# Token weights earlier, the mix's kernels transposed by DMA, and the mix's first and last groups moved into the neighbouring stages

## The diff under test

- The token weights of layer 1 (`TokenWeights`) and the broadcast load of their bias are made in `load_x`; SP no longer waits for that bias in `similarity`.
- `neighbours`: each `match_replace` is followed by the product of the row before; in layer 3 the first row's degree products come ahead of the last projection's subtraction.
- The remainders of the normalised graph (`an_l`) are made by DVE for rows 0 and 2 and by POOL for rows 1 and 3, in both propagations; before, POOL made 0 and 1.
- Two more batches are projected ahead, at the start of the last propagation.
- `kept` and `sim` of layer 0 lie in the mix's arrays `xT0` and `tl`. Both are dead late in the first propagation; there, in the steps 66 to 69, ACT and DVE split the four batches of group 0 into `tl`, and SP transposes them into `xT0` (`MixHead`).
- In the mix the weights are split in SBUF (ACT `k_hi`, DVE `k_lo`, both in the array `dd` read as float16) and transposed as eight 128 x 128 blocks by one DMA (`kT_in`).
- ACT's exponential and POOL's mask come ahead of the squares. The pipeline's depth is 1, not 2: normalisation, squares and sums of the last group move into `similarity` of layer 3 (`LastGroup`); `early` covers the batches from 8 on and stands right behind the last group's split, and the first eight batches' norms are made late.

```diff
-                    sp.dma_start(tokens.b1b[:], tokens.b1.partition_broadcast(P)).then_inc(b1_in, 16)
-                    sp.wait_ge(b1_in, 16)
...
+                        sp.dma_start(tokens.b1b[:], tokens.b1.partition_broadcast(P)).then_inc(b1_in, 16)
...
-                    for i in range(C):
-                        scaled_rows(i)
-                    for i in range(C // 2, C):
+
+                    def rest(i):
                         dve.wait_ge(an_hi, i + 1)
                         nc.vector.tensor_tensor(an_l[:, i, :], sim[:, i, :], an_h[:, i, :], ALU.subtract).then_inc(an_lo, 1)
+                    scaled_rows(0)
+                    scaled_rows(1)
+                    rest(0)
+                    scaled_rows(2)
+                    scaled_rows(3)
+                    rest(2)
...
+                if last:
+                    head = 6 * R
+                    last.moments(dve, range(0, 2))
+                    units(R, False)
+                    last.moments(dve, range(2, G))
+                    for base in range(2 * R, head, R):
+                        units(base, False)
+                    dve.wait_ge(last.sums, 1)
                 late.clamp(dve)
-                units(R, False)
+                units(head, False)
...
+    def take_hi(self, act, j):
+        self.k.nc.scalar.activation(self.tl[:, 0, j, :], self.k.X[:, j, :], ACT.Copy, scale=S_LN).then_inc(self.hi_r, 1)
+
+    def take_lo(self, dve, j):
+        dve.wait_ge(self.hi_r, j + 1)
+        self.k.nc.vector.scalar_tensor_tensor(self.tl[:, 1, j, :], self.k.X[:, j, :], S_LN, self.tl[:, 0, j, :], ALU.mult,
+                                              ALU.subtract).then_inc(self.lo_r, 1)
+
+    def transpose(self, sp):
+        for h, ready in enumerate((self.hi_r, self.lo_r)):
+            sp.wait_ge(ready, G)
+            sp.dma_start_transpose(out=self.xT[:, h].rearrange("p j d t -> p (j d) t"),
+                                   in_=self.tl[:, h].rearrange("p j n -> p (j n)")).then_inc(self.landed, 16)
+        sp.wait_ge(self.landed, 32)
...
+                    if s.live(1):
+                        g = s.at(1)
+                        settle(sp, o_d, g * G, k.idle["sp"])
+                        settle(sp, kt_l, g + 1, k.idle["sp"])
+                        sp.dma_start_transpose(out=kT[:].rearrange("p h j i -> p (h j) i"), in_=kernels).then_inc(kt_in, 16)
...
-                    if s.live(1):
-                        g = s.at(1)
-                        pe.wait_ge(k_r, g + 1)
-                        for j in range(G):
-                            last = nc.tensor.transpose(pkt[:, j * P:(j + 1) * P], gs[:, j * P:(j + 1) * P], k.ident[:])
-                        last.then_inc(kt_d, 1)
...
-                        pe.wait_ge(kt_l, g + 1)
+                        pe.wait_ge(kt_in, 16 * (g + 1))
...
-                pipeline(act, NG, 2, 2, step, ahead=1)
+                pipeline(act, NG, 1, 2, step, ahead=1)
...
                     if s.live(1):
-                        lo(kT_lo[:], pkt[:], kT_hi[:], S_K, kt_h, s.at(1) + 1, kt_l)
-                    if s.live(-1):
+                        lo(k_lo, gs[:], k_hi, S_K, kt_h, s.at(1) + 1, kt_l)
+                    if isinstance(s.i, int) and s.i == NG:
+
+                        dve.wait_ge(ns_d, (NG - LATE) * G)
+                        dve.wait_ge(v_d, NG * G)
+                        dve.wait_ge(cleared, 1)
+                        early.clamp(dve)
+                        early.invert(dve)
+                        early.refine(dve)
```

More of the change, by code:

```diff
@@ L18 @@
 NG = B // G
+LATE = 2
 TOPK = int(N * 0.3)
@@ L186, in __init__ @@
             self.rows = slice(0, P)
-            runs = [(slice(j * BAND + 1, j * BAND + RUN), slice(G + j, B, G)) if early else
-                    (slice(j * BAND, j * BAND + 1), slice(j, j + 1)) for j in range(G)]
+            runs = [(slice(j * BAND + LATE, j * BAND + RUN), slice(LATE * G + j, B, G)) if early else
+                    (slice(j * BAND, j * BAND + LATE), slice(j, LATE * G, G)) for j in range(G)]
         self.src = rows_bank[self.rows, :]
@@ L479, in _, with similarity @@
                 mix.lang.scale_and_hi_on_vector(dve, mix.a)
-def similarity(k, ctx_out, rows_bank, scale, layer, mix, ops, tokens, ahead):
+def similarity(k, ctx_out, rows_bank, scale, layer, mix, ops, ahead, last):
     nc = k.nc
@@ L550, in _ @@
                     gram(r, r, r == 0, False)
-                with strided(pe, R, B - R, R) as base:
+                head = R
+                if last:
+                    head = 5 * R
+                    for b in range(R, head):
+                        gram(b, b % R, False, False)
+                    last.add_sums(pe, rows_bank)
+                with strided(pe, head, B - R, R) as base:
                     for r in range(R):
@@ L602, in _ @@
                     split(r, r, True)
+                head = R
+                if last:
+                    head = 6 * R
+                    for b in range(R, 3 * R):
+                        split(b, b % R, False)
+                    last.normalise(act)
+                    for b in range(3 * R, 4 * R):
+                        split(b, b % R, False)
+                    last.squares(act, range(0, 2))
+                    for b in range(4 * R, 4 * R + 2):
+                        split(b, b % R, False)
+                    last.squares(act, range(2, G))
+                    for b in range(4 * R + 2, head):
+                        split(b, b % R, False)
                 late.take_root(act)
-                with strided(act, R, B, R) as base:
+                with strided(act, head, B, R) as base:
                     for r in range(R):
@@ L609, in similarity, with neighbours @@
     return pair, diag
-def neighbours(k, pair, diag, spare, ops, mix, tokens, ahead):
+def neighbours(k, pair, diag, spare, ops, mix, ahead):
     nc = k.nc
@@ L698, in worst_to_row, with add_degrees @@
                                      skip_group_check=True).then_inc(bad_row, 1)
+                def add_degrees(i):
+                    pe.wait_ge(a_ready, i + 1)
+                    for c in range(C):
+                        nc.tensor.matmul(dr[:, c:c + 1], raw[:, i, c * P:(c + 1) * P], k.ones[:, 0:1],
+                                         start=(i == 0 and c == 0), stop=(i == C - 1), skip_group_check=True)
                 if ahead:
@@ L736, in _ @@
                             worst_to_row()
[L737 to L742 removed]
+                        if b == ahead.COUNT - 1:
+                            pe.wait_ge(bad_seen, 1)
+                            add_degrees(0)
+                    add_degrees(1)
+                for i in range(2 if ahead else 0, C):
+                    add_degrees(i)
             @block.gpsimd
@@ L862, in _ @@
                                                    ALU.mult).then_inc(a_ready, 1)
+                for i in range(C):
+                    nc.vector.match_replace(raw[:, i, :], m8[:, i, :], raw[:, i, :], SENT).then_inc(pick, 1)
+                    if i > 0:
+                        product(i - 1)
+                product(C - 1)
                 if mix:
@@ L903, in propagate_and_mix_tokens, with _ @@
         with nc.Block() as block:
+            @block.sync
+            def _(sp):
+                mix_head.transpose(sp)
             @block.scalar
@@ L1151, in _ @@
                 nc.scalar.activation(degr[:], degc[:, 1, :], ACT.Sqrt).then_inc(deg_rt, 1)
+                for n in range(ahead.MORE):
+                    ahead.take_more(act, n)
                 def adjacency_hi():
@@ L1276, in _ @@
             def _(pe):
+                ahead.project_more(pe, 0)
                 def step(s):
@@ L1597, in step @@
                         norm_sums(s.at(2))
-                pipeline(pe, NG, 2, 2, step, ahead=1)
+                pipeline(pe, NG, 1, 2, step, ahead=1)
             @block.scalar
@@ L1633, in step @@
                         need(act, gl_d, g)
-                        act.wait_ge(xt_in, 32 * (g + 1))
-                        for e in range(C):
-                            act.wait_ge(tl_d, g * C + e + 1)
-                            nc.scalar.activation(tl_hi[:, e, :], work[e][:], ACT.Copy, scale=S_EVAC).then_inc(tl_h, 1)
+                        need(act, xt_in, 32 * g)
+                        for e in range(C - 1):
+                            lang_hi(g, e)
+                    if s.live(2):
+                        square(s.at(2), 0)
+                    if s.live(0):
+                        lang_hi(s.at(0), C - 1)
                     if s.live(2):
@@ L1850, in step @@
                         square_lo(s, 3)
-                    if s.live(1):
+                    if s.live(1) and not (isinstance(s.i, int) and s.i == NG):
                         g = s.at(1)
```

338 lines of the change are left out of this document (215 added, 123 removed).

## The program it belongs to

```python
# layers 0 and 3: graph convolution among the 512 features
x_norm = xn / max(norm(xn), 1e-12)
mean_sim = einsum('nbl,mbl->nm', x_norm, x_norm) / B       # 512 x 512
A = mean_sim where it is among the 153 largest of its row (not itself), else 0
An = dinv[:, None] * A * dinv[None, :]                     # degrees of the columns
out = einsum('sd,sbl->dbl', An, einsum('nbl,lo->nbo', xn, adj)) + bias
# layer 1: tokens mixed by W = adj * adj, plus a bias for each feature
out = einsum('bnf,nm->bmf', x, adj * adj) + bias
# layer 2 (the mix), for each batch, h = x[b], 128 x 512
z_l, z_g, v = h @ W_lang.T, h @ W_grav.T, h @ W_V.T
K_l = rows of relu(zn @ zn.T) * not_eye * adj, divided by max(their sum, 1e-8)   # zn: z_l, rows normalised
K_g = rows of exp(-d2 / (2 sigma^2)) * not_eye * adj, likewise                   # d2: squared distances of z_g
out = (w_l * K_l + (1 - w_l) * K_g) @ v @ W_O.T            # the weights K are 128 x 128
```

## Baseline

| | before |
|---|---|
| median of three timed runs | 1454.34 us (1453.33 to 1455.51) |
| the profiled execution's own time | 1451.42 us |
| span of the profiled execution | 1449.4 us |
| PE busy | 1321.2 us, 91% |
| DVE busy | 1078.8 us, 74% |
| ACT busy | 816.9 us, 56% |
| POOL busy | 562.8 us, 39% |

### Profiler output for the unedited kernel

How to read it: one execution, slowest core, us unless ns; L and a number is a source line. 1 busy time by engine, 2 the same in 40 slices (tenths; PEclk the granted TensorE clock), 3 DMA queues, 4 the chain that set the end, 5 groups by cost and what they waited for, 6 DMA issues and landing times. The chain is left out here.

```text
span 1449.4 us, 29936 instructions
## 1 busy us (share of the span) xinstructions
PE 1321.2 (91%) x8876; PEld 732.6 (51%) x8876; DVE 1078.8 (74%) x2173; ACT 816.9 (56%) x1366; POOL 562.8 (39%) x865
## 2 busy tenths in 40 slices
PE   6689988999999689999999999999935997899997
PEld 2246554555555245555555555555513666355553
DVE  0488887888888747887788877888776887466665
ACT  5634345777778534555545555544453446377776
POOL 0100135777778601322222222222231001588887
PEclk9889998999999899999999999999977998899999
DMA  9746200000000021111111111122003540122222
GB/s 323 263 159 220 92 0 1 2 0 0 0 0 0 11 48 30 30 30 30 29 29 29 29 29 29 30 38 38 12 1 129 193 145 1 37 88 80 83 83 95
DMA packets 106080, 89.39 MB, mean 62 GB/s; under 512 B 70828, under 2 KB 70956, under 8 KB 106024
## 3 DMA queue, kind: packets, MB, share of 16 engines
q1 hardware_dynamic: 105832, 88.62, 20.5%
q0 software_dynamic: 192, 0.07, 0.0%
HBM read 54.86 MB, written 17.04 MB: 50 GB/s over the span
## 5 line engine op out<-in xcount | busy, mean ns | idle before, releaser
L542 PE MATMUL pair<-unit_lo,unit_hi 128*128 128x512 f16 x512 | 179.2, 388 | 28.0 <-ACT unit_hi L600 25.4
L600 ACT ACTIVATE unit_hi<-kept 128x512 f16<-128x512 f32 x128 | 79.4, 630 | 124.5 <-DVE kept L566 80.3
L1831 POOL TENSOR_TENSOR sq_lo<-sq,sq_hi 128x512 f16<-128x512 f32 x60 | 69.4, 1156 | 191.4 <-ACT sq_hi L1614 191.4
L546 PE MATMUL diag<-unit_hi 128*128 128x128 f16 x512 | 113.7, 222 | 0.0
L544 PE MATMUL pair<-unit_hi 128*128 128x384 f16 (+2 forms) x384 | 106.8, 278 | 0.0
L566 DVE TENSOR_TENSOR kept<-x_all,sim 128x512 f32<-128x512 f32 x128 | 80.9, 686 | 30.1 <-DMA sim<-rn_rows 29.1
L1095 PE MATMUL po<-an_h,xwh 128*128 128x512 f16 x256 | 97.8, 382 | 0.0
L1096 PE MATMUL po<-an_l,xwh 128*128 128x512 f16 x256 | 97.6, 381 | 0.0
L1097 PE MATMUL po<-an_h,xwl 128*128 128x512 f16 x256 | 97.5, 381 | 0.0
L1591 PE MATMUL work<-m_h,xT 128*128 128x512 f16 x256 | 97.0, 379 | 0.0
L1592 PE MATMUL work<-m_l,xT 128*128 128x512 f16 x256 | 97.0, 379 | 0.0
(11 more groups left out here) (400 smaller groups left out, 4147.8 us busy)
## 6 DMA issues: line engine op xcount, KB each, us to landing
sim<-rn_rows SPq DMA_DIRECT2D x128, 256.0 KB, 3.6
x_all<-in_x_dram SPq DMA_DIRECT2D x16, 1024.0 KB, 14.5
out_dram<-x_all SPq DMA_DIRECT2D x64, 256.0 KB, 2.0
weights_a<-in_L_gnn_W_lang_dram SPq DMA_DIRECT2D x1, 1024.0 KB, 11.3
weights_b<-in_L_gnn_W_grav_dram SPq DMA_DIRECT2D x1, 1024.0 KB, 8.1
weights_a<-in_L_gnn_W_O_dram SPq DMA_DIRECT2D x1, 1024.0 KB, 10.3
an_h<-in_L_gnn_W_V_dram SPq DMA_DIRECT2D x1, 512.0 KB, 5.8
an_l<-in_L_gnn_W_V_dram SPq DMA_DIRECT2D x1, 512.0 KB, 7.0
```

The source lines that it names most:

```text
L542: nc.tensor.matmul(pair[i][:], stat, lo[:, r, :], start=first, stop=False, skip_group_check=True)
L546: last = nc.tensor.matmul(diag[:, i * P:(i + 1) * P], stat, stat, start=(first and i == 0), stop=final, skip_group_check=True)
```

## Measured

The kernel now needs 2.4% less time.

| | before | after |
|---|---|---|
| median of the timed runs | 1454.34 us (1453.33 to 1455.51) | 1420.99 us (1418.02 to 1421.20) |
| profiled execution: own time, span | 1451.42, 1449.4 us | 1420.99, 1419.3 us |
| TensorE, DVE, ACT, POOL busy | 91, 74, 56, 39% | 93, 76, 58, 40% |

The ratio is 0.9764, with a 95% interval of 0.9741 to 0.9787: faster by 33 us. The forecast was 1418 (own range 1408 to 1426).

The account below looks back on a forecast made before the run. It took the mix to be bound by TensorE and the seams between stages by other engines' chains. Its terms sum to -36.25 us: 1451.4 to 1415.2, or 1418 on the median's footing; own range 1408 to 1426.

Parts of the forecast that it names:

- Mix steps: Mix: four transposes leave TensorE (-7.4) with the waits ahead of them (-2.6), the DMA transpose being hidden: -10.0 us.
- The small margin that the prediction named on DVE: Mix steps: DVE's last remainder for the second Gram comes about 0.2 us ahead of its use.
- Mix's end: Mix to second similarity: weights sooner, last group's normalisation and squares moved out, norms stored and loaded earlier: -13.8 us.
- Head: Start of the mix: split and transposes move into the propagation, whose tail lengthens by 2.0 us: -6.5 us.
- third rival: Mix's head exposed: copies delay the propagation by 4.7 us, transposes end the stage; +5 us, 1423, chance 0.08.
- Second similarity: It takes over the last group's work: -2 if early gaps go, +5 if DVE's ring runs dry twice; taken as 0.
- second rival: Second similarity: the last group's work is not covered, as DVE feeds TensorE through the ring; +6 us, 1424, chance 0.12.
- sign of being wrong: The prediction is wrong if the second similarity takes more than 100 us, or the mix's output product waits for the transpose.
- First similarity: Near its start: without SP's wait for the bias nearly all of TensorE's 5.18 us pause goes: -5.0 us.
- The end: Behind the second similarity: degree products sooner in the selection, last propagation's remainders and early projections (-0.6): -1.25 us.
- the late transpose: Mix steps: the weights' DMA transpose lands late, 0.7 us a step; +10 us, 1428, chance 0.14.
- the slower kernel: Mix: the DMA path makes every step wait, 3.7 us in each of 15; 56 us, 1474, chance 0.03.

Follow-up runs that it names:

- square_first: Changed kernel with the first square back ahead of ACT's exponential and its remainder ahead of POOL's mask: 1429.27 us; the mix's full part 544.82 us.
- last_squares: Changed kernel; in the mix's last step ACT squares into free arrays, POOL takes remainders beside the reciprocal and behind the norm chain: 1419.48 us.
- head_in_mix: Changed kernel with the first group's split and transposes back at the head of the mix, behind the barrier: 1426.03 us.
- head_early: Changed kernel with the first group's copies and remainders moved from steps 66 to 69 to steps 12 to 15 of the propagation: 1415.52 us.
- moments_first: Changed kernel with the last group's statistics first in the second similarity, its normalisations and squares spread between ACT's splits: 1421.23 us; that stage 98.30 us.
- best: Changed kernel with the edits of head_early, last_squares and moments_first together: 1415.16 us, ratio 0.9743.
- no_more: Changed kernel without the two more batches projected ahead at the start of the last propagation: 1422.82 us.

## Review

### Why the prediction was right, and where it was not

- **Mix steps** (-10.0, measured -9.95): the mechanism is right, but that the sum is met so closely is luck, since three misses cancel. The transposes give 0.44 us a step, 6.6, not 7.4. The nine steps with a wait were longer by 0.50 us, 4.5 in all, where the waits were counted as 2.6; that went with the order, by which the weights are ready 0.85 us sooner, not 1.2. And the mix now starts 1.2 us slower: its first 5 us have a granted clock of 0.50, where it was 0.72 before, of which the forecast had nothing. The transpose was hidden as forecast (3.0 us to landing where 3.3 was taken, 3.9 us of cover where 4.3 was). The small margin that the prediction named on DVE, not the DMA, is the one that decides: square_first overdraws it.
- **Mix's end** (-13.8, measured -12.3): the order of events is as forecast. The term of 2.0 us by which the weights come sooner was 0.6, and the norm chain took 7.86 us to the stores where 6.95 was taken, since POOL's mask and remainders then stood beside DVE's rows; last_squares gives 1.6 back. The loads to TensorE's start took 0.6 less than the 7.4. That moving the last group brings the rest is read from the rows; no run puts the group back into the mix.
- **Head** (-6.5, measured -4.5): the copies' cost, between bounds of 0 and 4.7, was stepped through as 2.0; it is 3.9 (head_in_mix, head_early). Every remainder stood in the chain of the tail. The third rival came about in this half; its other half, the transposes at the end of the stage, did not.
- **Second similarity** (0, measured +3.6): the step "there is room" failed. It looked at ACT's and DVE's busy sums, but the last group's work comes in bursts on both, DVE is slowed by POOL beside it, and the ring of four batches runs dry once (1.75 us). The early gaps did not go, for which -2 stood: the norm chain's waits are 2.06 and 1.04 us at their later place, 2.07 and 1.04 before. The rest is mostly TensorE at work longer (94.58 against 93.06 us). This is the second rival in part, at 3.6 of its 6 us; moments_first and `best` show 1.4 to 2.4 of it to be a matter of place. The prediction's own sign of being wrong, more than 100 us, was missed by 0.3, and no_more, with the same code there, has 100.1.
- **First similarity** (-5.0, measured -3.9): the pause went, and with it the fall of the clock behind it (granted 0.50 from 82.7 to 87.1 us before; 1.00 from 79.0 to 83.6 now), for which the forecast had kept -6.5; but a later wait grew from 0.23 to 2.38, and the forecast did not ask what is late next. Among kernels with the same code the change is -3.2 to -5.3.
- **The end** (-1.25, measured -3.3): better than the sum, partly by the granted clock at the seam; among kernels with the same code it is -1.8 to -3.7. No run undoes the order of the remainders `an_l` or of the degree products, so these terms stay estimates.
- **Load and selection of layer 0** (+0.7 and -0.4, measured -0.5 and +0.7): below what these stages vary among kernels that share them.

The misses add to 6.1 us on the profiled execution's span; on the medians it was 3, since the profiled execution of before was 2.9 below its median and that of after is the median itself. So half of the closeness is the choice of executions, and misses against the forecast (the head, the mix's end, the second similarity, 7 us) were in part made up by the end's. None of the rivals on the DMA came about: neither the late transpose nor the slower kernel. The Trainium skill (VectorE: DVE Perf Modes, The three transpose paths) gives 1309 ns for one 128x128 bf16 block by DMA. Eight of them one after another would be 10.5 us, 6.2 beyond the cover that the forecast took, an estimate. The trace does not agree: it has no such wait, and 3.0 us for eight blocks.

### What to carry to other kernels

Work moved off the bound engine pays in full only where the engines that take it have slack at that moment, not on average: list what stands next to it on each engine, and whether POOL and DVE then run side by side. For work that must be done before a barrier, look for a place inside a stage that another engine bounds (steps 12 to 15 of a loop cost nothing, its tail 3.9 us), or in a wait that is there anyway. When a wait is taken away, the next-latest input is the forecast's real subject: here a remainder that the prediction gave 0.2 us to spare was worth 7 us.

### What the runs showed of the hardware

- DVE and POOL disturb each other. A POOL subtraction of 128x512 (1.15 us) lengthens some of DVE's operations beside it by about 0.9 us: four scalings 0.87 to 1.81, an operation on two arrays of SBUF 0.69 to 1.61, four such 2.50 to 4.42 and 4.40 for two of POOL's; POOL's two then take 3.24 and 2.97 us instead of 2.3. Not all are lengthened: a reciprocal keeps its 3.35 us, sums over a row their 0.67 (1044.60 and 1045.19 in the changed kernel, beside POOL's remainder of 1044.33), and four additions that read TensorE's result their 2.72 (1056.44 in last_squares, beside 2.27 of POOL). The Trainium skill says that the two share SBUF interfaces, with contention for DVE instructions in a two-port mode or with two SBUF inputs (GPSIMD Engine Reference, 1. Specifications). The trace agrees for the operations with two SBUF inputs and for those that keep their time; in which mode the scalings ran it does not show. The forecast had not drawn on it.
- A DMA transpose of eight 128x128 blocks lands in 3.0 us, one of sixteen in 4.6: 1.6 us for the second half.
- In the selection of layer 0 the same degree products took 5.01 us before and 6.14 after, with the same waits ahead of them. The table of windows has the granted clock as its third number from the end, first of the kernel before, then of the changed one:

```profile
208.00:210.50 2.50, 2.46 (x21) 2.46 (x22) 2.32 (x8) 0.70 (x2) 1.53 (x4) 0.95 0.00 0
210.50:213.10 2.60, 2.55 (x12) 2.46 (x12) 2.58 (x4) 1.72 (x3) 0.00 (x0) 0.50 0.00 0
```

```profile
203.50:206.00 2.50, 2.49 (x16) 2.49 (x16) 2.24 (x8) 0.73 (x2) 1.53 (x4) 0.69 0.00 0
206.00:209.70 3.70, 3.65 (x18) 3.56 (x17) 2.71 (x4) 1.69 (x3) 0.00 (x0) 0.50 0.00 0
```

In the one it fell to its lower level within the products, in the other near their start. The 1.1 us between them are more than the whole +0.7 of that stage.
